# Attention's first operands requested after the sixth chunk instead of the fourth, and three expert matrices loaded one stage later

## The chip, the cores and the metric

The kernel runs on one core of a Trainium2 chip. The metric is the device time of one execution in microseconds (us), median over runs. The core has five engines with instruction streams of their own: TensorE (PE) for matrix products, VectorE (DVE), ScalarE (ACT), GpSimd (POOL), and SyncE (SP), which here only waits on semaphores and requests transfers. Sixteen DMA engines carry the transfers.

## The reference, cut to what matters

One transformer block on x of shape (2, 2048, 256): attention with 16 heads of 16 columns, then a feed-forward part in which each token goes to one of 8 experts. Both parts have a modulated layer norm before and a gate behind.

```
mod = (silu(c) @ wmod).reshape(2, 6, 1, 256)           # sa, ca, ga, sb, cb, gb
h = layernorm(x) * (1 + ca) + sa
x = x + ga * attention(h, W_qkv, W_o)                   # 16 heads, causal, linear position bias
h = layernorm(x) * (1 + cb) + sb
e = argmax(h @ Wg + bg)                                 # one of 8 experts per token
x = x + gb * (gelu(h @ W1[e] + b1[e]) @ W2[e] + b2[e])  # 256 -> 1024 -> 256
```

## The kernel before, in words

Four stages follow one another. At the end of each, all engines wait for each other.

**Projection (`stage_qkv`).** The 4096 tokens are taken in NCH = 8 chunks of 512, the first CPB = 4 of which are the first sequence. For chunk n, DVE normalizes (`norm`), PE transposes (L838), ACT modulates (L740), PE multiplies with W_qkv: NF = 4 products for queries and keys (L873, unit u = 4n + f) and then the values (L890). ACT copies each unit from PSUM into the buffer `parts[u % 4]` (L784), DVE adds the second half of its split (L713, semaphore `part2`), and SP writes the buffer to the DRAM tensor `qk_rows` with two transfers of 128 KB (L557, semaphore `parts_out[u % 4]`). There are four `parts` buffers, so ACT may fill the buffer for unit u only when the write of unit u - 4 has landed:

```
if u >= NPARTS:
    act.wait_ge(parts_out[u % NPARTS], 32 * (u // NPARTS))
```

For each chunk SP requests, in the order of the code: x of chunk n + 2 (`xt`, L551), the eight writes (L557), up to three raw expert matrices of 1 MB (`RAW_LOADS`, L542; ACT sums their squares for a scale), and, behind the fourth chunk only, the operands of attention's first round (`load_round`, L407). Ahead of the latter SP waits until the writes of the first four chunks have landed. A round is four heads of one sequence. Its operands are 14 transfers: 12 of 128 KB from `qk_rows` into 16 partitions each, and 2 of 24 KB. All of SP's transfers use one queue.

**Attention (`stage_attention`).** Eight rounds in an order that a planner in the program writes out. Round 1's operands are requested at its start, and each later round's when its buffer is free.

**Mix (`stage_mix`).** Per tile of 128 tokens: output projection, residual sum into `x1_rows` (DRAM), layer norm, gate, choice of the expert. POOL scatters the normalized tokens into `sorted_h` (DRAM), sorted by expert, with 32 indirect transfers (L1675), 16 tiles behind. SP loads the second expert matrices `w2p[:, e]` (1 MB each, L1348), `W2_IN_MIX` = 6 of them spread over the chunks, the last two right behind the sixth, which falls to the last chunk. Then it waits for `tails_set` and requests eight transfers that put filler rows behind each expert's tokens (L1377). The stage ends when these and the scatters have landed.

**Experts (`stage_experts`).** 23 slots (SLOTS) of 256 or 128 tokens of one expert. SP loads a slot's rows `ht` and biases `b1c` (`load(i)`, L1739 and L1743), two slots ahead. PE does `up(i)` (L1822) and, one slot later, `down(i - 1)` (L1837, L1844). The first `up` waits until all eight second matrices are there (`g.w2_in`), though only `down` reads them.

Of the kernel before, what the change touches and what calls it, by code (L numbers as in the profile page):

```python
# [21 lines left out]
CPB = S // CH  # L22
# [5 lines left out]
E, F = 8, 1024  # L28
# [4 lines left out]
SLOTS = WIDE + E - 1  # L33
# [36 lines left out]
C_TILE = C_REGION + E  # L70
C_SLOT = C_TILE + SLOTS + 2
C_END = C_SLOT + SLOTS + 2
HALF_END = 3 * P + P // 2


# [354 lines left out]
def stage_qkv(nc, g):  # L430
    with ExitStack() as ctx:
# [76 lines left out]
        with nc.Block() as block:  # L508
            @block.sync
            def _(sp):  # L510
# [35 lines left out]
                for n in range(NCH):  # L546
                    b, c = n // CPB, n % CPB
                    if n + 2 < NCH:

                        sp.wait_ge(normed, n + 1)  # L550
                        sp.dma_start(xt[:, n % 2, :, :], x_v[n + 2]).then_inc(x_in[n % 2], 16)  # L551
                    for f in range(NF):
                        u = n * NF + f

                        sp.wait_ge(part2, u + 1)
                        for z in range(2):
                            sp.dma_start(  # L557
                                g.qk_rows[b * NG + (f % 2) * 2 + z, f // 2, :, :, c * CH:(c + 1) * CH]
                                .rearrange("s r t -> r s t"),
                                parts[z * 64:(z + 1) * 64, u % NPARTS, :, :]).then_inc(parts_out[u % NPARTS], 16)  # L560
                    if n == 1:
                        tables()
                    for m in RAW_LOADS.get(n, ()):
                        load_raw(m)
                    if n == CPB - 1:

                        for i in range(NPARTS):
                            sp.wait_ge(parts_out[i], 32 * len(range(i, CPB * NF, NPARTS)))
                        sp.wait_ge(tables_out, 16 * TABLES)
                        load_round(sp, g, 0, 0)  # L570
# [697 lines left out]

def stage_mix(nc, g):
    with ExitStack() as ctx:
        sb, pb, sem = open_stage(nc, ctx)
# [49 lines left out]
        region = g.const[:, C_REGION:C_REGION + E]  # L1323

        MIX, NORM, SCALED, TURN, GATE, SCATTER = 1, 2, 3, 6, 7, 4 * TPC
        W2_IN_MIX = 6
        CHOSEN, PLACED = 6, 4
        COUNT = TPC + GATE + 6

# [3 lines left out]
        with nc.Block() as block:  # L1333
            @block.sync
            def _(sp):
# [6 lines left out]

                def load_x(n):
                    sp.dma_start(x1[:, n % NX, :, :], x_v[n]).then_inc(x_in[n % NX], 16)

                def load_weights(e):

                    sp.dma_start(g.w2p[:, e, :, :, :].rearrange("p s k n -> p s (k n)"), g.w2_rows[e]  # L1348
                                 ).then_inc(g.w2_in, 16)

                load_at(0)
                load_x(0)
# [4 lines left out]
                for n in range(NCH):  # L1357
                    if n + NX - 1 < NCH:
                        if n:

                            sp.wait_ge(x1_out[(n - 1) % NX], 16 * ((n - 1) // NX + 1))
                            sp.wait_ge(scaled, TPC * n)
                        load_x(n + NX - 1)

                    sp.wait_ge(x1_ready, TPC * (n + 1))
                    sp.dma_start(x1_v[n], x1[:, n % NX, :, :]).then_inc(x1_out[n % NX], 16)
                    if n + NAT < NCH:
                        load_at(n + NAT)
                    for e in range(n * W2_IN_MIX // NCH, (n + 1) * W2_IN_MIX // NCH):
                        load_weights(e)  # L1370

                for e in range(W2_IN_MIX, E):
                    load_weights(e)
                sp.wait_ge(tails_set, 1)
                for e in range(E):
                    r = sp.value_load(tails[0:1, e:e + 1], min_val=e * REGION, max_val=e * REGION + NTOK)
# [308 lines left out]
def stage_experts(nc, g):  # L1685
    with ExitStack() as ctx:
# [42 lines left out]
        with nc.Block() as block:  # L1729
            @block.sync  # L1730
            def _(sp):
                def load(i):

                    u = i % 2
                    if i >= 2:
                        sp.wait_ge(x_lo, i - 1)
                        sp.wait_ge(g_done, FC * (i - 1))
                    r = sp.value_load(g.start[0:1, i:i + 1], min_val=0, max_val=FILL)  # L1738
                    sp.dma_start(ht[:, u, 0:TILES[i], :],  # L1739
                                 g.sorted_h[bass.ds(r, TILES[i] * P), :].rearrange("(n p) d -> p n d", p=P)  # L1740
                                 ).then_inc(h_in[u], 16)
                    e = sp.value_load(g.expert[0:1, i:i + 1], min_val=0, max_val=E - 1)
                    sp.dma_start(b1c[:, u, :], g.b1_cols[bass.ds(e, 1)].rearrange("a p n -> p (a n)")  # L1743
                                 ).then_inc(h_in[u], 16)

                load(0)
                sp.wait_ge(zeroed, 1)
                sp.dma_start(b2s[0:3], g.b2_rows.rearrange("s (e n) -> s e n", e=E)).then_inc(b2_in, 16)
                for i in range(1, SLOTS):
                    load(i)  # L1750
                for u in range(2):
                    sp.wait_ge(h_in[u], 32 * len(range(u, SLOTS, 2)))
# [47 lines left out]
            def _(pe):  # L1800
# [28 lines left out]
                def down(i):  # L1829

                    e = pe.value_load(g.expert[0:1, i:i + 1], min_val=0, max_val=E - 1)
                    if i == 0:
                        pe.wait_ge(b2_set, 1)
                    for n in range(TILES[i]):
                        if i:
                            pe.wait_ge(y_copied, FIRST[i - 1] + n + 1)
# [11 lines left out]

                turn_in(0)
                pe.wait_ge(ones_set, 2)  # L1850
                pe.wait_ge(g.w2_in, 16 * E)
                for i in range(SLOTS):
                    up(i)
                    if i + 1 < SLOTS:
# [207 lines left out]
```

## Time and profile before

| what | value |
|---|---|
| median of 3 runs (lowest, highest) | 1274.6 us (1272.77, 1275.13) |
| the profiled execution's own time | 1272.95 us |
| its span, first to last instruction | 1271.2 us |
| mean granted TensorE clock | 0.938 of full speed |
| PE, DVE, ACT, POOL busy | 89%, 74%, 69%, 41% of the span |
| bytes moved by the DMA queue that SP uses | 105.29 MB of 119.60 MB |

The shares are averages over four stages with different limits, so they don't say what a change in one stage is worth; the rows below are therefore taken stage by stage. "Idle before" in a row is time in which the engine did nothing just before that instruction, and the arrow names what ended it.

### The profile page before, as it was taken

To read this page: it belongs to the slowest core of one execution; us is meant where nothing else is said; L and a number is where in the kernel's file an instruction comes from. 1 tells how busy PE (TensorE), PEld (TensorE's weight loads), DVE (VectorE), ACT (ScalarE), POOL (GpSimd) and SP (SyncE) were. 2 spreads that over 40 slices of the span, in tenths; PEclk is the share of its full clock that TensorE was granted. 3 is DMA by queue.
4 is the path that set the end of the run, shared out by engine and by line. 5 is a ranking of instruction groups with operands and counts; after the bars stand their busy time and mean duration, and the time that the engine had idled before them with its cause. 6 is when DMAs were issued, how large, how long until landed. Compare 5 with 4: busy or idle time off the path is not lost. (4 is left out here: it accounts for less than half of the span.)

```text
span 1271.2 us, 26492 instructions
## 1 busy us (share of the span) xinstructions
PE 1128.6 (89%) x9355; PEld 556.3 (44%) x9355; DVE 945.0 (74%) x1571; ACT 874.2 (69%) x1774; POOL 525.4 (41%) x859
## 2 busy tenths in 40 slices
PE   7887588899999999999999999999699089999995
PEld 4544222232332333333333333322287069999874
DVE  5645689898899998999999998990088446666653
ACT  3665245588788888888888888887465056666663
POOL 3000024365566656656746631101038514444432
PEclk9997678899899999999999999998799589999998
DMA  9895701133123142241241130000299712222210
GB/s 307 278 310 157 167 5 39 38 75 58 68 66 100 43 86 79 67 83 55 72 94 43 54 59 10 2 10 9 71 290 332 200 39 71 73 74 66 62 43 6
DMA packets 96194, 119.60 MB, mean 94 GB/s; under 512 B 30197, under 2 KB 79609, under 8 KB 94846
## 3 DMA queue, kind: packets, MB, share of 16 engines
q1 hardware_dynamic: 90786, 105.29, 30.4%
q0 software_dynamic: 5280, 12.61, 3.1%
q8 instruction: 79, 1.29, 0.4%
q14 instruction: 49, 0.40, 0.1%
HBM read 82.36 MB, written 37.07 MB: 94 GB/s over the span
## 5 line engine op out<-in xcount | busy, mean ns | idle before, releaser
L1166 DVE TENSOR_REDUCE part<-ps_s 128x2 f32<-128x1024 f32 (+2 forms) x576 | 636.5, 1158 | 63.6 <-PE ps_s L1031 42.4
L1128 ACT ACTIVATE pr<-ps_w 128x512 f32<-128x512 f32 (+2 forms) x1152 | 579.3, 578 | 139.1 <-PE ps_w L1056 132.2
L1056 PE MATMUL ps_w<-qh,kh 53*128 53x512 f16 (+3 forms) x1280 | 333.7, 358 | 21.8 <-DMA qh<-mrow 12.7
L1076 PE MATMUL ps_o<-pr,vall 128*32 128x512 f32 (+3 forms) x2560 | 308.2, 556 | 0.3
L1031 PE MATMUL ps_s<-kh,qh 51*128 51x512 f16 (+3 forms) x1280 | 269.1, 363 | 28.1 <-DVE part L1166 22.2
L1056 PEld LDWEIGHTS ps_w<-qh,kh 53*128 53x128 f16 x1280 | 96.7, 95 | 278.5 <-ACT pr L1128 225.0
L1211 POOL TENSOR_SCALAR_AFFINE_SELECT pr<-pr 128x512 f32<-128x512 f32 x128 | 80.2, 637 | 201.3 <-ACT pr L1128 200.4
L1249 POOL TENSOR_SCALAR wst<-wst,ffn 128x256 f32<-128x256 f32 x128 | 118.4, 925 | 100.6 <-ACT pr L1128 99.1
L1877 ACT ACTIVATE ge<-ps,b1c,ffn 128x256 f32<-128x256 f32 (+1 forms) x184 | 86.7, 520 | 81.0 <-PE ps L1822 81.0
L1900 DVE SCALAR_TENSOR_TENSOR gp<-ge,ffn,gp 128x512 f16<-128x512 f32 (+1 forms) x92 | 62.0, 673 | 92.7 <-ACT gp L1880 92.7
L1822 PE MATMUL ps<-hp,w1p 128*128 128x256 f16 (+1 forms) x1104 | 118.1, 262 | 5.8 <-DVE hp L1892 5.6
L1031 PEld LDWEIGHTS ps_s<-kh,qh 51*128 51x128 f16 x1280 | 66.1, 94 | 128.7 <-DVE part L1166 94.5
L1822 PEld LDWEIGHTS ps<-hp,w1p 128*128 x1104 | 99.5, 99 | 22.8 <-issue 8.1
L1844 PE MATMUL ps_y<-w2p,gp 128*128 x936 | 108.0, 273 | 0.0
L1844 PEld LDWEIGHTS ps_y<-w2p,gp 128*128 128x128 f16 x936 | 90.8, 98 | 11.0 <-issue 0.2
L1076 PEld LDWEIGHTS ps_o<-pr,vall 128*32 128x32 f32 x2560 | 51.8, 109 | 87.8 <-issue 65.3
L1039 PE MATMUL ps_s<-mask_h,half_b 64*128 64x128 bf16 (+1 forms) x1024 | 71.9, 207 | 0.0
L1760 POOL TENSOR_TENSOR held<-held 128x1 f32<-128x1 f32 x78 | 16.0, 206 | 133.4 <-DVE ys L1937 115.1
L1039 PEld LDWEIGHTS ps_s<-mask_h,half_b 64*128 64x128 bf16 x1024 | 56.7, 98 | 17.9 <-issue 0.9
L1880 ACT ACTIVATE gp<-ge,ffn 128x512 f16<-128x512 f32 (+1 forms) x92 | 60.4, 657 | 3.0
L873 PE MATMUL ps_q<-hT,wqkv 128*128 128x512 f32 x128 | 56.9, 596 | 3.7 <-ACT hT L740 3.7
L713 DVE SCALAR_TENSOR_TENSOR parts<-ps_q,scale,parts 128x512 f16<-128x512 f32 x32 | 23.6, 749 | 37.5 <-ACT parts L784 37.2
(224 smaller groups left out, 1114.6 us busy)
## 6 DMA issues: line engine op xcount, KB each, us to landing
w1p<-in_w_dram SPq DMA_DIRECT2D x8, 1024.0 KB, 8.6
w1p<-in_w SPq DMA_DIRECT2D x8, 1024.0 KB, 10.0
qk_rows<-parts SPq DMA_DIRECT2D x64, 128.0 KB, 3.2
wst<-in_w_dram SPq DMA_DIRECT2D x16, 512.0 KB, 4.2
wst<-in_w SPq DMA_DIRECT2D x16, 512.0 KB, 3.5
w_rows<-parts SPq DMA_DIRECT2D x16, 512.0 KB, 3.3
w2p<-w_rows SPq DMA_DIRECT2D x8, 1024.0 KB, 9.2
qh<-qk_rows SPq DMA_DIRECT2D x48, 128.0 KB
```

Source lines behind the costliest of these rows:

```text
L1031: mm = nc.tensor.matmul(ps_s[:, buf, j // 2, at:at + n], qh[r % 2][row:row + R_MAX, j % 2, q0:q0 + P], kh[r % 2][row:row + R_MAX, j % 2, i ...
L1039: mm = nc.tensor.matmul(ps_s[:, buf, j // 2, at:at + P - first], g.half_b[row:row + 64, half, :], g.mask_h[row:row + 64, half * P:half * P ...
L1056: mm = nc.tensor.matmul(ps_w[:, bank, n * w:(n + 1) * w], kh[r % 2][row:row + R_ALL, j % 2, kb * P:(kb + 1) * P], qh[r % 2][row:row + R_AL ...
L1076: mm = nc.tensor.matmul(ps_o[HW * j:HW * (j + 1), col:CH], vall[:, b * (S // P) + kb, at:at + HW], pr[:, (r * NS + s) % NPR, j, col:CH], s ...
L1128: nc.scalar.activation(pr[:, gs % NPR, j:j + h, col:CH], ps_w[:, n % NW, 0:h * w].rearrange("p (h q) -> p h q", h=h), ACT.Exp, scale=exp_s ...
L1166: nc.vector.tensor_reduce(into, ps_s[:, at % 2, :, 0:h * n].rearrange("p b (h k) -> p b h k", h=h), AX.X, ALU.max).then_inc(s_read, 1)
L1211: nc.gpsimd.affine_select(block_, block_, [[0, G], [1, P]], ALU.is_ge, 0.0, base=0, channel_multiplier=-1).then_inc(masked, 1)
L1249: nc.gpsimd.tensor_scalar(piece, piece, scale, None, ALU.mult).then_inc(split, 1)
L1822: mm = nc.tensor.matmul(ps_1[:, bank % NB1, f % Q, 0:TILES[i] * P], g.w1p[:, bass.ds(e, 1), w, k, cols].rearrange("p a n -> p (a n)"), hp[ ...
L1844: mm = nc.tensor.matmul(ps_y[:, n, 0:D], gp2[:, i % 2, h, f, n * P:(n + 1) * P], g.w2p[:, bass.ds(e, 1), w, f, :].rearrange("p a n -> p (a ...
L1877: nc.scalar.activation(ge[:, f, 0:w], ps_1[:, bank % NB1, f % Q, 0:w], ACT.Gelu, bias=b1c[:, i % 2, f:f + 1], scale=scale_of(S_UP)).then_i ...
L1900: nc.vector.scalar_tensor_tensor(gp2[:, i % 2, 1, at, 0:w], ge[:, at, 0:w], scale_of(S_G), gp2[:, i % 2, 0, at, 0:w], ALU.mult, ALU.subtra ...
```

## The change

Two things move on SP's queue, and one wait moves on PE. No work is added or taken away.

- `load_round(sp, g, 0, 0)` stands behind chunk n = CPB + 1 = 5 (the sixth) instead of n = CPB - 1 = 3 (the fourth), with the waits ahead of it.
- `W2_IN_MIX` goes from 6 to 5. The mix stage loads five second matrices, one each behind chunks 1, 3, 4, 6 and 7 (before: one behind 1, 2, 3, 5 and 6, and three behind 7). The last three are requested by the experts' stage behind the rows of slots 0 and 1.
- PE's wait for all eight second matrices stands ahead of the first `down` instead of the first `up`.

```diff
+W2_IN_MIX = 5
...
-                    if n == CPB - 1:
+                    if n == CPB + 1:
                         for i in range(NPARTS):
                             sp.wait_ge(parts_out[i], 32 * len(range(i, CPB * NF, NPARTS)))
                         sp.wait_ge(tables_out, 16 * TABLES)
                         load_round(sp, g, 0, 0)
...
+def load_second(sp, g, e):
+
+    sp.dma_start(g.w2p[:, e, :, :, :].rearrange("p s k n -> p s (k n)"), g.w2_rows[e]).then_inc(g.w2_in, 16)
...
-        W2_IN_MIX = 6
...
                     for e in range(n * W2_IN_MIX // NCH, (n + 1) * W2_IN_MIX // NCH):
-                        load_weights(e)
-
-                for e in range(W2_IN_MIX, E):
-                    load_weights(e)
+                        load_second(sp, g, e)
+
                 sp.wait_ge(tails_set, 1)
...
-                for i in range(1, SLOTS):
+                load(1)
+                for e in range(W2_IN_MIX, E):
+                    load_second(sp, g, e)
+                for i in range(2, SLOTS):
                     load(i)
...
                     if i == 0:
                         pe.wait_ge(b2_set, 1)
+                        pe.wait_ge(g.w2_in, 16 * E)
...
-                pe.wait_ge(g.w2_in, 16 * E)
```

In the projection stage SP's row of requests around the fourth chunk was as follows before: the last write of that chunk, the three raw matrices, the round's operands, then the fifth chunk. In these rows `in_w_dram` and `in_w` are the raw first and second expert matrices, landing in the memory of `w1p`.

```order
L557 DMA qk_rows<-parts 64x2x512
L542 DMA w1p<-in_w_dram 128x2x1024 [waits raw_squared]
L542 DMA w1p<-in_w 128x8x256 [waits raw_squared]
L542 DMA w1p<-in_w_dram 128x2x1024 [waits raw_squared]
L407 DMA qh<-qk_rows 16x2x2048 [waits parts_out3,parts_out2,tables_out,parts_out1,parts_out0]
L407 DMA qh<-qk_rows 16x2x2048 x2
L407 DMA kh<-qk_rows 16x2x2048 x3
L407 DMA kh<-pos_rows 3x4096
...
L551 DMA xt<-in_x 128x4x256 [waits normed]
L557 DMA qk_rows<-parts 64x2x512 [waits part2]
```

In the changed kernel the same requests stand two chunks later on SP, between the sixth chunk's last write and the seventh chunk's first (lines there are one higher).

```order
L558 DMA qk_rows<-parts 64x2x512 [waits part2]
L558 DMA qk_rows<-parts 64x2x512
L408 DMA qh<-qk_rows 16x2x2048 [waits parts_out3,parts_out2,tables_out,parts_out1,parts_out0]
L408 DMA qh<-qk_rows 16x2x2048 x2
L408 DMA kh<-qk_rows 16x2x2048 x3
L408 DMA kh<-pos_rows 3x4096
...
L558 DMA qk_rows<-parts 64x2x512 [waits part2]
```

So what stands right behind the round's requests is the seventh chunk's first write, where before it was x and then the fifth chunk's first write; no raw matrix stands right ahead of them any more. At the end of mix SP's row was this before: the writes of the residual sum and the second matrices, then the fillers.

```order
L1366 DMA x_rows<-x 128x4x256 [waits x1_ready]
L1348 DMA w2p<-w_rows 128x4096
L1366 DMA x_rows<-x 128x4x256 [waits x1_ready]
L1348 DMA w2p<-w_rows 128x4096 x3
L1376 TENSOR_LOAD tails [waits tails_set]
```

In the changed kernel SP requests the three matrices in the experts' stage, behind the second slot's rows and biases and ahead of the third slot's.

```order
L1737 DMA ht<-sorted_h 128x2x257
L1740 TENSOR_LOAD expert
L1740 ISA x2
L1741 ISA
L1741 DMA b1c<-in_b_cols 128x8
L1274 DMA w2p<-w_rows 128x4096 x3
L1736 TENSOR_LOAD start [waits g_done,x_lo]
```

They moved past the eight filler transfers and the end of the mix stage, and the third slot's rows now stand behind them.

## Rows read from the trace of the kernel before

**Rows 1.** Busy time: stretch, length, PE, PEld, DVE, ACT, POOL, clock, DMA, GB/s.

```profile
0.00:135.00 135.00, 106.96 (x350) 63.78 (x350) 75.07 (x233) 69.60 (x127) 11.60 (x23) 0.94 0.82 254
```

**Rows 2.** Waits, 55 to 137 us: total us, times, longest us.

```profile
ACT parts L784 <- DMA qk_rows<-parts: 12.9, 2, 11.6
```

**Rows 3.** ACT by time (start, us): chunks' first copies, one second.

```profile
62.31 0.69 ACT L784 ACTIVATE parts<-ps_q,scale 128x512 f16<-128x512 f32 x1 [1.28 <-DMA qk_rows<-parts]
75.44 0.69 ACT L784 ACTIVATE parts<-ps_q,scale 128x512 f16<-128x512 f32 x1 [1.04 <-PE ps_q L873]
99.17 0.69 ACT L784 ACTIVATE parts<-ps_q,scale 128x512 f16<-128x512 f32 x1 [11.64 <-DMA qk_rows<-parts]
113.30 0.69 ACT L784 ACTIVATE parts<-ps_q,scale 128x512 f16<-128x512 f32 x1 [2.03 <-PE ps_q L873]
124.93 0.69 ACT L784 ACTIVATE parts<-ps_q,scale 128x512 f16<-128x512 f32 x1 [3.72 <-PE ps_q L873]
126.87 0.69 ACT L784 ACTIVATE parts<-ps_q,scale 128x512 f16<-128x512 f32 x1 [1.25 <-PE ps_q L873]
```

**Rows 4.** SP's requests by time, with the us each took.

```profile
74.43 2.31 SPq L542 DMA_DIRECT2D w1p<-in_w_dram  x1
78.12 1.26 SPq L407 DMA_DIRECT2D qh<-qk_rows  x3
...
84.63 7.86 SPq L557 DMA_DIRECT2D qk_rows<-parts  x8
```

**Rows 5.** DVE in order of time: the fifth chunk's last unit.

```profile
84.15 0.75 DVE L713 SCALAR_TENSOR_TENSOR parts<-ps_q,scale,parts 128x512 f16<-128x512 f32 x1 [0.86 <-ACT parts L784]
```

**Rows 6.** PE by time: transposes behind the wait; attention's first product.

```profile
104.49 1.97 PE L838 MATMUL ps_t<-const,xn 128*128 128x128 f32 x8 [10.81 <-DVE xn L594]
135.29 0.29 PE L1031 MATMUL ps_s<-kh,qh 51*128 51x128 f16 x4 [1.57 <-PEq L508]
```

**Rows 7.** Busy time, columns as in rows 1: the wait; a later round.

```profile
95.00:100.00 5.00, 0.00 (x0) 0.00 (x0) 0.11 (x1) 0.83 (x2) 0.00 (x0) 0.60 1.09 344
105.00:110.00 5.00, 5.00 (x17) 4.28 (x16) 1.87 (x4) 5.00 (x10) 0.00 (x0) 0.54 0.45 108
469.00:471.00 2.00, 1.93 (x22) 0.59 (x19) 2.00 (x3) 1.86 (x5) 0.81 (x2) 1.00 1.02 131
```

**Rows 8.** That round's first request; DMA busy tenths, 462 to 482.

```profile
463.51 1.27 SPq L407 DMA_DIRECT2D qh<-qk_rows  x3
DMA  0000079999998999989999999995498989898410
```

**Rows 9.** Another round, 279 to 299 us; lone writes, 100 to 112.

```profile
279.84 1.26 SPq L407 DMA_DIRECT2D qh<-qk_rows  x3
DMA  0003999798999998999999989948210000000016
qk_rows<-parts SPq DMA_DIRECT2D x8, 128.0 KB, 2.4
```

**Rows 10.** Mix: PE's waits for a DMA, 914 to 992; busy time (rows 1).

```profile
PE ps_i L1392 <- DMA at<-att_rows: 9.0, 1, 9.0
992.00:993.00 1.00, 0.00 (x0) 0.00 (x0) 0.93 (x4) 0.00 (x0) 0.69 (x2) 0.50 0.14 53
```

**Rows 11.** End of mix, start of experts: SP, POOL, PE by time.

```profile
976.90 2.15 SPq L1348 DMA_DIRECT2D w2p<-w_rows  x3
992.71 9.33 SPq L1377 DMA_DIRECT2D sorted_h<-filler  x8
1003.18 0.96 POOL L1675 DMA_INDIRECT sorted_h<-h,slots  x1 [0.30 <-issue]
1018.34 0.36 SPq L1743 DMA_DIRECT2D b1c<-in_b_cols  x1
1038.78 0.27 PE L1837 MATMUL ps_y<-b2s,one 128*128 x1
```

**Rows 12.** Landing of the eight second matrices, from request.

```profile
DMA to landing us min/median/max: 5.9/9.2/14.9
```

More of the change, by code:

```diff
@@ L1344, in load_x @@
                     sp.dma_start(x1[:, n % NX, :, :], x_v[n]).then_inc(x_in[n % NX], 16)
-                def load_weights(e):
-                    sp.dma_start(g.w2p[:, e, :, :, :].rearrange("p s k n -> p s (k n)"), g.w2_rows[e]
-                                 ).then_inc(g.w2_in, 16)
                 load_at(0)
```

## Prediction

> **What bounds the kernel now.** I looked first at the busy time of the projection stage [rows 1]: 135 us, in which no engine is the bound throughout, since PE is busy for 107 and the DMA engines for 0.82 of it. So I asked the list of waits for its second half [rows 2]. One wait stands out: ACT's copy into `parts` waited 12.9 us in two pieces for writes to `qk_rows`, 11.6 of it at once. PE's transposes behind it waited 10.81 us for DVE's normalized tokens [rows 6]. The order of time on ACT shows where [rows 3]. The first copies of the fourth and fifth chunks start at 62.31 and 75.44, 13.13 us apart. The sixth chunk's starts at 99.17, 23.73 us later, after 11.64 us of waiting for a write. By then the whole stage stands: neither PE nor ACT did anything from 95 to 99 us, and DVE nothing before its 0.11 us [rows 7].
>
> Which write? The copy of unit 20 needs the write of unit 16, the fifth chunk's first. SP requested that one at 84.63, behind the 14 transfers of round 0 that it began to request at 78.12, and these behind three raw matrices, the last at 74.43 [rows 4]. The queue was full: at 95 to 100 us the DMA engines were busy all the time. The fourth chunk's units had the same three raw matrices ahead of their writes and no round, and there ACT waited for nothing but PE (the row at 75.44). Another chunk earlier the raw matrices cost 1.28 us (the row at 62.31). So the round's operands, not the raw matrices, make the long wait.
>
> From the end of the wait the stage is paced by PE. The seventh chunk's first copy comes 14.13 us after the sixth's, the eighth's 11.63 us after that, and attention's first product at 135.29 [rows 6]. The 14.13 is long, since PE had idled 10.81 us: the granted clock fell to 0.60 on the mean of 95 to 100 us and was 0.54 at 105 to 110 [rows 7], mostly the lower of its two levels, 1.2 GHz, instead of 2.4.
>
> **The change part by part.** *The round leaves its old place.* Unit 20 is then due one pace after unit 16, at 75.44 + 13.13 = 88.57, instead of 99.17: 10.60 us earlier. It still waits about 1.04 us for PE, which is why this is less than the 11.64. If the raw matrices cost it what they cost the fourth chunk, 1.28 us, the gain is 11.64 - 1.28 = 10.36. That is the lower bound of this term.
>
> *The clock stays up.* Without the idle stretch the sixth chunk should take 13.13 us, not 14.13: 1.00 us more, or nothing if the long chunk had another cause. Together the eighth chunk's first copy could start 11.60 us earlier, at 113.33.
>
> *The round's new place.* Unit 23's split ends at 84.15 + 0.75 + 13.13 = 98.03 (unit 19's end [rows 5] plus one pace). SP then requests its two writes. Eight of these took 7.86 us with their waits [rows 4], so about 1 each at most: the round's first request stands at about 99.2. The wait for the first four chunks' writes is long met there. The 14 requests and the one for x took 84.63 - 78.12 = 6.51 us [rows 4], so unit 24's writes are requested by 105.7, although the unit is ready earlier. They lie behind the round in the queue. Without other traffic ahead, a round of the attention stage keeps the DMA engines busy from its first request at 463.51 to about 475.3 and from 279.84 to about 293 (the tenths are 0.5 us each) [rows 8, 9]: 11.8 and 13.2 us. So the operands are through at 111.0 to 112.4. A chunk's write alone lands 2.4 us after its request [rows 9]. Put behind the operands in full, unit 24 lands at 113.4 to 114.8. ACT wants it at 113.33 for unit 28: a wait of 0.1 to 1.5 us in the last chunk. The next copy has 1.25 us of idle time for PE ahead of it (the row at 126.87) that covers most of this. Unit 25's write lies behind unit 24's and may add some tenths. I take 0.4 us of loss. Bounds: nothing if the round goes as fast as SP asks for it (6.51 us); and, if the landing takes as long as it did before with the raw matrices ahead (99.17 - 78.12 = 21.05 us), unit 24 lands at 99.2 + 21.05 = 120.3, 6.9 us late, of which 1.25 is covered: 5.7 us of loss.
>
> The Trainium skill, page "SBUF — State Buffer", section "Door 1: The DMA port swizzle", says that a transfer's rate goes by the ports that its partitions reach, and gives 104 GB/s for partitions 0 to 15. Each of the 12 large transfers fills 16 partitions. At that figure 12 x 131 KB would take an estimated 15.1 us, unit 24 would land at 99.2 + 15.1 + 2.4 = 116.7, 3.4 us late, 2.1 us of that would be lost, and the time would be 1263.5 us on the profiled execution's base. The trace does not agree in the size: 131 GB/s in the middle of a round [rows 7], as if neighbouring transfers overlapped, and the measured 11.8 to 13.2 us decide.
>
> Does attention then wait for the operands? They are through at 112.4 at the latest by the sum above, 11 us before attention would start at 135.29 - 11.2 = 124.1. No cost.
>
> *The second matrices leave the mix stage's end: nothing.* Three were requested there at 976.90 [rows 11], but by 992 to 993 us the DMA engines were busy for only 0.14 of the time [rows 10]. The eight fillers are requested from 992.71 on, because SP waits for `tails_set`, and POOL issues scatters one by one up to 1003.18. What ends the stage thus starts on an empty queue already. Bounds: 0, and a gain of one scatter's step, 0.96 + 0.30 = 1.3 us, if some single engine still had a scatter waiting behind a matrix. The other five only change their places between the chunks; PE's list there has no wait for a transfer but the stage's first [rows 10], so that hides.
>
> *They arrive in the experts' stage: nothing.* Behind slot 1's biases (request at 1018.34) SP would ask for three transfers in 2.15 us as before, until about 1020.9. The slowest of the eight landed 14.9 us after its request, the median 9.2 [rows 12]: 1035.8 at the latest. The first `down` starts at 1038.78 [rows 11], so PE's moved wait has 3 us to spare even then. In between stand PE's first two `up`, which hide it. If the cover is gone, each us later than 1038.8 costs one. The two slots' rows that these need are requested ahead. The wait at the first `up` holds nothing today, since the matrices landed by 976.90 + 2.15 + 14.9 = 994.
>
> **Sum.** -10.60 - 1.00 + 0.4 + 0 + 0 = -11.2 us. Against the profiled execution's own 1272.95 us that is 1261.75. The median of the runs shown is 1.65 us higher and would give 1263.4. I say 1262.6, between the two. A measurement of this kernel can tell about 0.2%, 2.5 us, from no change.
>
> **The rivals.** (a) *The wait comes back in the last chunk.* The queue is in order, and the same kind of write again stands right behind the round. For it: the 0.1 to 1.5 us above are already at the edge, and the round's rate is from another stage. Against it: no raw matrix and no x stand ahead there, and in the last chunk no transposes and no norm hang on the copy, since PE needs only `part2` of the chunk before. At the upper bound the gain is 11.6 - 5.7 = 5.9: 1267 us on the profiled base, 1268.7 on the median's. 10%.
>
> (b) *The mix stage also gets shorter.* The 1.3 us above: 1260.4 on the profiled base. Against it, the 0.14. 8%.
>
> (c) *The raw matrices made the wait, and moving the round changes nothing.* Then unit 20 still starts near 99 and the time stays at 1273 to 1275. Against it, the row at 75.44. 3%.
>
> (d) *Slower: the last matrices hold the first `down`.* Three MB that land behind slot rows, gathers and PE's instruction loads. It decides against the change only when they land more than 11.2 + 2.5 = 13.7 us after 1038.8, which is 32 us after their request, more than twice the longest landing. The time would be over 1275. 4%, together with anything that I do not see.
>
> The likeliest, with only a small wait left, has 75%. Faster by over 0.2% are the likeliest, (a) and (b), 93%; same 3%, slower 4%. The range reaches from (b) to (a): 1259.5 to 1268.5 us.
>
> **What would show it.** Right: ACT's copy of unit 20 starts near 88.6 with no long wait for `qk_rows`; the granted clock stays at 1.00 through the sixth and seventh chunks; the round's first request stands near 99 and attention's first product near 124; a wait of at most 1.5 us before unit 28. The stretch from there to mix's last scatter, and from there to the first `down`, is as long as before. Wrong: an ACT wait of several us for `qk_rows` in the eighth chunk (a); a first `down` that waits for `w2p` (d); a shorter time from POOL's last scatter to the first rows of the experts' stage (b).

## The result, and the profile after

| | before | changed |
|---|---|---|
| median of 6 executions each (lowest, highest) | 1273.16 us (1266.95, 1275.13) | 1255.95 us (1254.48, 1262.47) |
| ratio of changed to before | | 0.9893, 95% interval [0.9868, 0.9918] |
| profiled execution, its own time | 1272.95 us | 1261.1 us |
| its span | 1271.2 us | 1259.4 us |
| its mean granted clock | 0.938 | 0.946 |

The changed kernel is faster by 1.1%. The forecast for the profiled execution, 1261.75 on a base of 1272.95, is a ratio of 0.9912 and lies inside the interval. The median, 1255.95, lies below the low end of the forecast range, 1259.5, while the profiled execution is inside it. How much of that is the change and how much is scatter between executions is taken up below, in the sum and in the last section.

First the busy time by stretch, of the changed kernel; the columns are those of [rows 1].

```profile
0.00:125.00 125.00, 104.53 (x350) 61.63 (x350) 74.92 (x233) 69.61 (x127) 11.45 (x23) 0.99 0.89 274
95.00:100.00 5.00, 4.52 (x25) 3.71 (x24) 3.06 (x7) 4.91 (x9) 0.00 (x0) 1.00 0.37 101
105.00:110.00 5.00, 4.79 (x18) 2.29 (x18) 4.59 (x17) 2.51 (x6) 0.00 (x0) 1.00 1.04 135
```

The first 125 us now hold all 350 matrix products that took 135 us in [rows 1]. The stretch from 95 to 100 us, in which PE did nothing [rows 7], holds 4.52 us of PE, and the clock is 1.00 there and at 105 to 110. PE's total shrank from 106.96 to 104.53 us for the same 350 products, since hardly any of them runs at the lower clock any more.

Then ACT in order of time, the first copies of the fourth to the eighth chunk (units 12, 16, 20, 24 and 28) and one more, as in [rows 3].

```profile
64.07 0.69 ACT L785 ACTIVATE parts<-ps_q,scale 128x512 f16<-128x512 f32 x1 [3.19 <-DMA qk_rows<-parts]
...
77.20 0.69 ACT L785 ACTIVATE parts<-ps_q,scale 128x512 f16<-128x512 f32 x1 [1.04 <-PE ps_q L874]
...
90.61 0.69 ACT L785 ACTIVATE parts<-ps_q,scale 128x512 f16<-128x512 f32 x1 [1.30 <-DMA qk_rows<-parts]
...
103.74 0.69 ACT L785 ACTIVATE parts<-ps_q,scale 128x512 f16<-128x512 f32 x1 [1.04 <-PE ps_q L874]
...
116.41 0.69 ACT L785 ACTIVATE parts<-ps_q,scale 128x512 f16<-128x512 f32 x1 [4.77 <-DMA qk_rows<-parts]
117.32 0.69 ACT L785 ACTIVATE parts<-ps_q,scale 128x512 f16<-128x512 f32 x1 [0.23 <-PE ps_q L874]
```

Unit 20 starts at 90.61 instead of 99.17, and the 11.64 us ahead of it are 1.30. The pace from there to unit 24 is 13.13 us, where it was 14.13. A new idle time of 4.77 us stands before unit 28.

SP's requests and PE's products around the round's new place and the stage's end, by time:

```profile
101.52 1.38 SPq L408 DMA_DIRECT2D qh<-qk_rows  x3
...
107.72 17.19 SPq L558 DMA_DIRECT2D qk_rows<-parts  x16
```

```profile
109.06 1.09 PE L839 MATMUL ps_t<-const,xn 128*128 128x128 f32 x8 [0.21 <-DVE xn L595]
109.99 3.62 PE L891 MATMUL ps_v<-wqkv,hT 128*128 128x256 f32 x16
...
120.54 3.62 PE L891 MATMUL ps_v<-wqkv,hT 128*128 128x256 f32 x16
125.75 0.29 PE L1032 MATMUL ps_s<-kh,qh 51*128 51x128 f16 x4 [1.59 <-PEq L509]
```

PE's transposes wait 0.21 us for normalized tokens, not 10.81, and attention's first product stands at 125.75 instead of 135.29 [rows 6]: 9.54 us earlier.

The end of mix and the start of the experts' stage, SP and PE by time, against [rows 11]:

```profile
980.12 9.29 SPq L1375 DMA_DIRECT2D sorted_h<-filler  x8
...
1005.62 0.36 SPq L1741 DMA_DIRECT2D b1c<-in_b_cols  x1
1006.02 1.59 SPq L1274 DMA_DIRECT2D w2p<-w_rows  x3
1017.00 0.41 SPq L1737 DMA_DIRECT2D ht<-sorted_h  x1
```

```profile
1026.51 0.60 PE L1809 MATMUL ps_x<-const,ht 128*128 128x128 f32 x4
1026.94 0.27 PE L1839 MATMUL ps_y<-b2s,one 128*128 x1
```

The three matrices are requested behind slot 1's biases, 20.9 us before the first `down`, whose row has no idle time ahead of it.

The stages of all profiles, from the starts of their rows: attention from its first product to its last transposes, mix from its first product to the experts' first transposes, and from there to the first `down`. From the first `down` to the end every profile takes 232.3 to 232.5 us. The ratio is to the kernel before on the same chip, in turn with it; e1 to e4 shared one chip (kernel before: median 1267.08 of 18 executions), e5 to e8 another (1270.42 of 23), e9 to e11 a third (1269.43 of 16).

| kernel | ratio, 95% interval | first product | attention | mix | to `down` |
|---|---|---|---|---|---|
| before | 1 | 135.29 | 773.35 | 98.80 | 21.66 |
| changed | 0.9893 [0.9868, 0.9918] | 125.75 | 770.28 | 98.86 | 22.33 |
| e1: the round alone | 0.9906 [0.9875, 0.9938] | 124.32 | 766.02 | 98.91 | 22.71 |
| e2: the matrices alone | 0.9998 [0.9972, 1.0024] | 135.03 | 763.71 | 97.70 | 21.81 |
| e3: round behind the seventh | 0.9919 [0.9889, 0.9950] | 126.88 | 764.98 | 97.54 | 21.92 |
| e4: the changed kernel again | 0.9922 [0.9895, 0.9950] | 124.38 | 765.02 | 104.13 | 22.05 |
| e5: before, seven buffers | 0.9961 [0.9938, 0.9984] | 133.72 | 764.44 | 98.73 | 22.57 |
| e6: round at attention's start | 0.9989 [0.9961, 1.0017] | 140.16 | 763.76 | 98.82 | 22.24 |
| e7: two matrices behind the fifth | 0.9869 [0.9837, 0.9902] | 125.04 | 764.73 | 97.63 | 21.81 |
| e8: five matrices at old places | 0.9876 [0.9849, 0.9903] | 125.10 | 766.84 | 98.47 | 21.40 |
| e9: x first, seven buffers | 0.9949 [0.9931, 0.9966] | 127.71 | 770.98 | 100.07 | 22.21 |
| e10: x first, four buffers | 1.0015 [0.9999, 1.0031] | 135.61 | 771.22 | 102.65 | 22.26 |
| e11: changed, seven buffers | 0.9906 [0.9879, 0.9934] | 123.86 | 766.26 | 99.11 | 22.26 |

### The profile page after: what moved, and what is told of

Same layout as the page of the kernel before. It is cut to its first block and busy times, and to the rows that moved or that the text cites. A ratio compares the mean times of both kernels' runs of the same rounds, so it can differ in the third digit from the quotient of the medians.

```text
span 1259.4 us, 26492 instructions
## 1 busy us (share of the span) xinstructions
PE 1123.2 (89%) x9355; PEld 553.6 (44%) x9355; DVE 944.5 (75%) x1571; ACT 873.8 (69%) x1774; POOL 526.1 (42%) x859
## 5 line engine op out<-in xcount | busy, mean ns | idle before, releaser
L1040 PEld LDWEIGHTS ps_s<-mask_h,half_b 64*128 64x128 bf16 x1024 | 56.4, 97 | 17.5 <-issue 0.4
```

The source lines that it names most:

```text
L1040: mm = nc.tensor.matmul(ps_s[:, buf, j // 2, at:at + P - first], g.half_b[row:row + 64, half, :], g.mask_h[row:row + 64, half * P:half * P ...
```

## Experiments

The theory of the forecast: SP's queue is served in order, so what the projection stage needs soon comes some 10 us late when it stands behind the round, and the round costs nothing where nothing urgent stands behind it. Rivals: the raw matrices make the wait; the gain comes from the second matrices; it is a matter of the four `parts` buffers.

**Which part of the change (e1, e2).** e1 is the kernel before with the round moved, e2 the changed kernel with the round back at its old place.

```diff
e1, against before
-                    if n == CPB - 1:
+                    if n == CPB + 1:
e2, against changed
-                    if n == CPB + 1:
+                    if n == CPB - 1:
```

> Only the round's requests move to behind the sixth chunk; the second matrices stay in the mix stage. Theory (the whole gain comes from the projection stage): attention's first product at 125 to 126.5 us as in the changed kernel, mix and experts as long as before, ratio to before 0.987 to 0.993. Rival (the second matrices' move gives what lies beyond the 9.5 us of the projection stage, some 4 us): ratio 0.9925 or above, and the time 3 to 4 us over the changed kernel's.

> Only the second matrices and PE's wait for them move; the round stays behind the fourth chunk. Theory: nothing, ratio 0.998 to 1.002; ACT still waits 10 to 12 us for a write at the sixth chunk, attention's first product stays at 134 to 136 us, 98.8 us from mix's first transpose to the experts' first, no wait for w2p at the first down. Rival (the mix stage or the experts get shorter by it): ratio 0.995 to 0.997 and one of the two stages 3 to 4 us shorter.

ACT's copy of unit 20, of e1 and then of e2:

```profile
89.21 0.69 ACT L784 ACTIVATE parts<-ps_q,scale 128x512 f16<-128x512 f32 x1 [1.22 <-DMA qk_rows<-parts]
```

```profile
99.31 0.69 ACT L785 ACTIVATE parts<-ps_q,scale 128x512 f16<-128x512 f32 x1 [10.36 <-DMA qk_rows<-parts]
```

e1 has all of the gain, 0.9906, and e2 none, 0.9998 [0.9972, 1.0024]. On one chip the first product goes from 135.03 (e2) to 124.32 (e1), 10.7 us. The gain is the round's, and the matrices' part is less than the timing tells apart from nothing.

**The changed kernel again, on that chip (e4).**

> The changed kernel itself beside the three others on one chip. Theory: attention's first product at 125 to 126.5, ratio 0.985 to 0.993, equal to the kernel with the round alone. If the stretch at the end of attention (32nd round of rows to the last transpose), 2.2 us shorter in the one profile, is shorter by a chance of the granted clock, it comes out between the two profiled values here, or at either; if the change makes it, it is short again in every profile with the round moved and long in those without.

The ratio is 0.9922 [0.9895, 0.9950], the first product at 124.38. Two things stand in this profile that its neighbours help to read. On ACT, unit 28 again has an idle time ahead of it:

```profile
115.05 0.69 ACT L785 ACTIVATE parts<-ps_q,scale 128x512 f16<-128x512 f32 x1 [5.31 <-DMA qk_rows<-parts]
115.97 0.69 ACT L785 ACTIVATE parts<-ps_q,scale 128x512 f16<-128x512 f32 x1 [0.23 <-issue]
```

e1, with the round at the same place, has none for a DMA. Its ACT rows:

```profile
113.97 0.69 ACT L784 ACTIVATE parts<-ps_q,scale 128x512 f16<-128x512 f32 x1 [3.72 <-PE ps_q L873]
115.91 0.69 ACT L784 ACTIVATE parts<-ps_q,scale 128x512 f16<-128x512 f32 x1 [1.25 <-PE ps_q L873]
```

Yet both start attention within 0.06 us of each other. The main reason is in the second of these fences: even without any late write, ACT idles 3.72 us before unit 28 until PE has its product, as it did in [rows 3]. An idle time is put down to what ended it, and the 5.31 and 4.77 hold those 3.72 us. How late the copy really was, one reads from the pace. From unit 24 to unit 28 it takes 11.63 us undisturbed (e1: 113.97 - 102.34; [rows 3] the same). In the changed kernel the copy was due at 103.74 + 11.63 = 115.37 and came at 116.41: 1.04 us late. The next copy's idle time shrank from 1.25 to 0.23 and took up 1.02 of it. From the seventh chunk's value products (109.99) to attention's first product it is 15.76 us, against 15.73 in e1 (from 108.59): the late write cost 0.03 us. In e4 the copy came later still, and 0.56 us of that was lost (worked out in the next section); e4 meets e1 all the same because its seventh chunk's value products had started 0.50 us sooner, at 108.09.

The other thing is a wait in the mix stage, on DVE for x of the last chunk, which makes this profile's mix the longest, 104.13 us:

```profile
955.79 0.42 DVE L1621 TENSOR_TENSOR x<-ps_a,x 128x256 f32<-128x256 f32 x1 [4.19 <-DMA x<-in_x]
```

A second matrix had been requested 1.8 us ahead of that x. Whether the matrices' new places between the chunks make such a wait was the question of e7 and e8.

**Other places for the matrices (e7, e8).** Both are the changed kernel with its five matrices of the mix stage elsewhere: two behind the fifth chunk, and the first five places of before.

```diff
-                    for e in range(n * W2_IN_MIX // NCH, (n + 1) * W2_IN_MIX // NCH):
e7
+                    for e in {1: (0,), 4: (1, 2), 6: (3,), 7: (4,)}.get(n, ()):
e8
+                    for e in {1: (0,), 2: (1,), 3: (2,), 5: (3,), 6: (4,)}.get(n, ()):
```

> The changed kernel with two second matrices instead of one behind the mix stage's fifth chunk, where the last chunk's x is requested next (none behind its fourth). Theory (the 4.2 us that the last chunk waited for x in one of the profiles come from the matrix right ahead of it in the queue): the last chunk's x lands 2 to 3 us later than behind one matrix, DVE waits 2 to 7 us for it at that chunk's first tile, and from mix's first transpose to the experts' first it is 100 to 106 us instead of 97.5 to 99. Rival (that wait was an accident of one execution): no wait for x, 97.5 to 99.

> The changed kernel with the mix stage's five matrices at their places of before (behind chunks 1, 2, 3, 5 and 6); round and last three matrices as changed. Theory: no wait for x in the last chunk, 97.5 to 99 us from mix's first transpose to the experts' first, attention's first product at 124 to 126, ratio to before 0.988 to 0.994, at or below the changed kernel's. Rival (places in mix don't matter): as the changed kernel within 1 us, with a wait for x now and then.

In e7 two matrices stand ahead of an x instead of one, and the mix stage took 97.63 us without that wait, as the rival of its expectation had it; the ratio is 0.9869. In e8 mix took 98.47. Nor did e2, e3, e11 or the first profile of the changed kernel show the wait. But e10 and e6 of the experiments below show it, 2.80 and 1.05 us long, for the seventh chunk's x, and their mix stage is that of the kernel before:

```profile
964.05 0.42 DVE L1623 TENSOR_TENSOR x<-ps_a,x 128x256 f32<-128x256 f32 x1 [2.80 <-DMA x<-in_x]
```

In all three a matrix had been requested right ahead of that x, and so it was in most profiles that have no such wait. A matrix ahead of x is thus not enough to make it, and it does not come from the new places; why it stands in three of the thirteen profiles is not known. The intervals of e7 and e8 overlap those of the changed kernel: no version here is shown to beat it.

**Other places for the round (e3, e6).** e3 is the changed kernel with the round one chunk later, behind the seventh. e6 is the kernel before with round 0 requested at attention's start, ahead of round 1.

```diff
e3, against changed
-                    if n == CPB + 1:
+                    if n == CPB + 2:
e6, against before
                         for i in range(NPARTS):
                             sp.wait_ge(parts_out[i], 32 * len(range(i, CPB * NF, NPARTS)))
                         sp.wait_ge(tables_out, 16 * TABLES)
-                        load_round(sp, g, 0, 0)
...
+                load_round(sp, g, 0, 0)
                 load_round(sp, g, 1, 1)
```

> As the changed kernel, with the round's requests behind the seventh chunk instead of the sixth, so that only the eighth chunk's writes stand behind them, for which no copy waits. Theory (the wait of 4.8 us left before unit 28 is again the round in front of unit 24's write): that wait is gone, unit 28's copy starts near 113, the operands are through 12 to 13 us after their request, near 123 to 125, and attention's first product starts at 123.5 to 125.5; 0 to 2 us faster than the changed kernel. Rival (the same transfer is then waited for at attention's start): the first product waits over 2 us for the operands and starts at 126 or later; no gain or a loss against the changed kernel.

> The kernel before with round 0 requested as attention's first transfers, ahead of round 1's, instead of behind the fourth chunk. Theory: no copy waits over 2 us for a write in the sixth chunk or later, the projection stage ends at 123 to 124.5 us, and attention's first product then waits for the whole round, 12 to 14 us: it starts at 136 to 139, ratio 1.000 to 1.006. That is the price of the round in the open. Rival (the projection stage is slowed by the raw matrices): a wait of 8 us or more stays in the sixth chunk and the first product starts at 145 or later.

PE's first product of attention, of e3 and then of e6:

```profile
126.88 0.40 PE L1032 MATMUL ps_s<-kh,qh 51*128 51x128 f16 x4 [3.41 <-DMA kh<-pos_rows]
```

```profile
140.16 0.40 PE L1031 MATMUL ps_s<-kh,qh 51*128 51x128 f16 x4 [17.06 <-DMA kh<-pos_rows]
```

In e3 the round was requested from 113.18 on and came 13.70 us later, 2.5 us after e1's start of attention; unit 28 waits for PE alone there. This is the rival of e3's expectation. One chunk later is too late for attention, though the total (0.9919) can't be told from the changed kernel's. In e6 nothing of the round stands in the projection stage, the raw matrices are where they were, and unit 20 came at 89.56:

```profile
89.56 0.69 ACT L783 ACTIVATE parts<-ps_q,scale 128x512 f16<-128x512 f32 x1 [1.37 <-DMA qk_rows<-parts]
```

Of its idle time of 1.37 us PE alone makes 1.04. So the raw matrices by themselves do not make the long wait. But they lengthen it when the round stands behind them, as the kernel before shows (columns of [rows 1]):

```profile
74.00:84.00 10.00, 9.79 (x35) 5.60 (x34) 5.66 (x17) 7.16 (x15) 0.00 (x0) 1.00 1.06 386
84.00:95.00 11.00, 8.44 (x23) 3.76 (x21) 2.07 (x5) 3.53 (x7) 0.00 (x0) 1.00 1.06 172
```

The round was requested from 78.12 on, but until 84 the DMA engines still moved 386 GB/s, the rate at which the matrices go, and only then did it fall towards that of a round. The write behind it landed 21.05 us after the round's first request, in the changed kernel 14.89. Had it taken 14.89 in the old place too, it would have landed at 93.01, an estimate, and unit 20 would have been 4.4 us late instead of 10.6. So some 6 us of the 10.6 seem to be what else stood in the queue: the three matrices ahead of the round, and one x of 512 KB between it and the write. No run has the round in its old place without the matrices. In e6 the round now lies in the open: requested from 124.50, landed 15.66 us later, attention 5 us later than in the kernel before and 1.2 us beyond what I expected. The time hardly moves against before (0.9989 [0.9961, 1.0017]); why the 5 us do not show in it is not settled.

The busy time of e6 in that gap shows how a round moves when nothing else runs (it is followed there by round 1):

```profile
128.00:133.00 5.00, 0.00 (x0) 0.00 (x0) 0.00 (x0) 0.00 (x0) 0.00 (x0) 0.50 1.03 127
133.00:138.00 5.00, 0.00 (x0) 0.00 (x0) 0.00 (x0) 0.00 (x0) 0.00 (x0) 0.50 1.07 134
```

The DMA engines are busy all the time, at 127 to 134 GB/s.

**What it is that stood behind the round (e5, e9, e10).** Two things did in the kernel before: the seventh chunk's x, and the fifth chunk's writes. e5 is before with seven `parts` buffers, so that ACT can do without the late write for three units more. e10 is before with the round one request later, behind that x. e9 is both together.

```diff
e5 and e9
-NPARTS = 4
+NPARTS = 7
...
-        wp2 = g.parts[:].rearrange("p b s n -> p (b s n)").rearrange("p (b s n) -> p b s n", b=2, s=2)
+        wp2 = g.parts[:, 0:4].rearrange("p b s n -> p (b s n)").rearrange("p (b s n) -> p b s n", b=2, s=2)
e9 and e10
                         sp.dma_start(xt[:, n % 2, :, :], x_v[n + 2]).then_inc(x_in[n % 2], 16)
+                    if n == CPB:
+                        for i in range(NPARTS):
+                            sp.wait_ge(parts_out[i], 32 * len(range(i, CPB * NF, NPARTS)))
+                        sp.wait_ge(tables_out, 16 * TABLES)
+                        load_round(sp, g, 0, 0)
...
-                    if n == CPB - 1:
...
-                        load_round(sp, g, 0, 0)
```

> The kernel before with seven parts buffers instead of four; the round stays behind the fourth chunk and nothing else moves. Theory (ACT's long wait is a wait for a buffer whose write stands behind the round): unit 20's copy needs unit 13's write, which landed long ago, so the wait of 10 to 12 us before it is gone; it starts one pace, 13.1 us, after unit 16's. At most some 2 to 3 us remain at unit 23, which needs unit 16's write, landing near 99. Attention's first product at 124 to 127 us, ratio 0.988 to 0.995. Rival (the queue is full and holds the stage through x, through the raw matrices or through SP, whatever the buffers are): the sixth or seventh chunk still stands for 8 us or more, and the first product stays at 132 to 136.

> The kernel before with its four parts buffers, and with the round behind the seventh chunk's x request. The fifth chunk's writes still stand behind the round. If the late write of unit 16 alone is enough for the whole stall, ACT waits 10 to 12 us for qk_rows before unit 20 as in the kernel before, the first product at 133 to 136 us, ratio 0.997 to 1.001. If the x was the true cause and the buffer wait only ran beside it, the wait shrinks below 4 us and the first product comes at 124 to 128 us, ratio below 0.993.

> The kernel before with seven parts buffers, and with the round requested behind the seventh chunk's x request instead of ahead of it (still ahead of the fifth chunk's writes). If the queue's order is the whole cause (everything that stands behind the round in it comes 10 us and more late, writes and x alike), nothing that the stage needs soon stands behind the round any more: no wait of over 3 us for qk_rows or xt in the projection stage, attention's first product at 124 to 126 us, the ratio to the kernel before 0.989 to 0.993. If the round itself slows the stage, for example because DMA engines are full and the x ahead of it is late as well, the first product stays at 130 us or later with a wait of 5 us or more, ratio above 0.995.

My theory for e5, that the late write is the whole cause, missed: the first product came at 133.72, not at 124 to 127, as its rival had it. DVE of e5, by time: the wait for a write is gone, and one for x has taken its place.

```profile
98.83 1.41 DVE L583 BATCH_NORM_STATS2 st<-xt 128x6 f32<-128x256 f32 x4 [8.29 <-DMA xt<-in_x]
```

ACT of e10: with x ahead of the round, the write alone makes the whole wait.

```profile
99.51 0.69 ACT L784 ACTIVATE parts<-ps_q,scale 128x512 f16<-128x512 f32 x1 [11.90 <-DMA qk_rows<-parts]
```

DVE, ACT and PE of e9: of both waits a rest is left.

```profile
91.62 1.40 DVE L583 BATCH_NORM_STATS2 st<-xt 128x6 f32<-128x256 f32 x4 [0.75 <-DMA xt<-in_x]
```

```profile
100.10 0.69 ACT L784 ACTIVATE parts<-ps_q,scale 128x512 f16<-128x512 f32 x1 [1.74 <-DMA qk_rows<-parts]
```

```profile
103.21 7.13 PE L873 MATMUL ps_q<-hT,wqkv 128*128 128x512 f32 x16 [3.09 <-ACT hT L740]
```

Either of the two is enough to hold the stage: attention starts at 133.72 with the x late, at 135.61 with the write late, and at 127.71 with the x ahead of the round and the write needed three units later, 7.9 us earlier than e10 on the same chip. My expectation for e9 was 124 to 126, so that was short by 1.7 us, and the ratio 0.9949 lies beyond the expected 0.993. The rest is the same queue: the write of unit 16 landed at 100.10 there (99.51 in e10, 99.17 before), 20.9 us after the round's first request at 79.22, and with seven buffers unit 23 still has to wait for it. The number of `parts` buffers thus decides which late transfer is waited for first (with the x out of the way, seven instead of four are worth the 7.9 us between e10 and e9); that the transfers are late is the queue's doing.

**Is the idle time before unit 28 on the path (e11)?** The changed kernel with seven buffers, in which that copy needs no late write.

```diff
e11, against changed: the lines of e5
```

> The changed kernel with seven parts buffers. If the changed kernel's wait of 4.7 to 5.3 us before unit 28 is off the path (PE's last products set the end of the stage), it goes and attention's first product stays at 124 to 125.7 us, ratio to the kernel before 0.987 to 0.994. If it costs what the forecast thought (all beyond the 1.25 us that PE idles), about 3.5 us come back: the first product at 120.5 to 122 us and 3 us less than the changed kernel, ratio near 0.988 or lower.

ACT of e11 at unit 28, and its first product of attention:

```profile
113.49 0.69 ACT L785 ACTIVATE parts<-ps_q,scale 128x512 f16<-128x512 f32 x1 [3.72 <-PE ps_q L874]
```

```profile
123.86 0.29 PE L1032 MATMUL ps_s<-kh,qh 51*128 51x128 f16 x4 [1.58 <-PEq L509]
```

The idle time is 3.72 us, for PE, and the first product stands at 123.86. From the value products at 108.12 to there it is 15.74 us, as in e1 and in the changed kernel. So the late write before unit 28 costs next to nothing in the changed kernel's profile, as the pace said, and removing it brought none of the 3.5 us that the rival of the expectation had.

## Why the prediction was right, and where it was off

**The round leaves its old place: right, 10.60 forecast.** In the changed kernel's profile unit 20 came 8.56 us earlier. The missing 2.04 us are not the change's: 1.76 us stood already before unit 12 (64.07 against 62.31, the latest and the earliest of all thirteen profiles), which the moved round can't reach, since its requests in neither kernel come before that; 0.28 is unit 20's own 1.30 us for a write instead of 1.04 for PE, inside the lower bound that I gave for the raw matrices. On one chip, e1 had unit 20 at 89.21, against 88.57 forecast, 10.10 us earlier than e2.

**The clock stays up: right to the digit, 1.00.** The sixth chunk takes 13.13 us at a clock of 1.00. The lower clock behind the stall was a cost of the stall: there 16 products that take 3.62 us elsewhere in the stage took 5.29.

```profile
106.25 5.29 PE L890 MATMUL ps_v<-wqkv,hT 128*128 128x256 f32 x16
```

**The round's new place: right, with a badly put sign.** The round was requested at 101.52, not 99.2, because the units before came 2.0 us late. The write behind it let ACT go on 14.89 us after that, where I had 14.2 to 15.6; the copy was 1.04 us late, where I had 0.1 to 1.5; and the next copy's 1.25 us covered it, as I said they would. I took 0.4 us of loss, and it was 0.03. In e4 the copy was late by 115.05 - 101.84 - 11.63 = 1.58 us, the next copy's idle time took up 1.02 of it, and 0.56 remained: from the value products at 108.09 to 124.38 it is 16.29 us against 15.73. In e7 and e8, with the copy 0.95 and 1.00 us late, nothing was lost. So the term has the right form, and the cover ends at about 1 us. What failed is my sign for rival (a), "an ACT wait of several us for `qk_rows` in the eighth chunk": 4.77 us stood there, and (a) had not come true. For the same reason "a wait of at most 1.5 us before unit 28" was not met as it stands: the 0.1 to 1.5 us were the copy's lateness, and 3.72 us of waiting for PE come on top. The sign had to be the copy's lateness against its pace.

The rate of the Trainium skill, page "SBUF — State Buffer", section "Door 1: The DMA port swizzle", gave an estimate of 17.5 us from request to landing. The trace had 14.89, and 127 to 134 GB/s for rounds alone in e6 instead of 104, so the choice of the measured rounds held.

**The raw matrices: right alone, too simple together.** e6 shows unit 20 late by 0.33 us with them alone (1.37 - 1.04), and e3, with them and no round there either, by nothing; rival (c) fell. But "the round's operands, not the raw matrices, make the long wait" leaves out that the round waited behind the matrices, most of some 6 us of the 10.6 by the estimate under e6. The gain did not hang on that, since the change takes the round away from both the matrices and the write.

**The second matrices: right within what can be told.** Mix took 98.86 us, before 98.80; the stretch to the first `down` 22.33, before 21.66, and over all profiles 21.40 to 22.71, with the longest in e1, where no matrix had moved. Rival (d) fell. Rival (b), a mix stage up to 1.3 us shorter, stays open: on the chip of e1 the kernels with moved matrices had 97.70 and 97.54 (and once 104.13, with the wait for x) against 98.91, on the next 97.63 and 98.47 against 98.73 and 98.82, on the third 99.11 against 100.07 and 102.65 (the latter with a wait for x), but the profiles of before and the changed kernel show no difference. One profile each and a timing of 0.9998 [0.9972, 1.0024] don't settle a size of 1 us.

**The sum.** -8.56 - 1.00 + 0.03 makes -9.53, and the first product came 9.54 us earlier (10.7 on one chip), against the -11.2 forecast. The span shrank by 11.8, so 2.3 us came from elsewhere: attention was 3.07 us shorter, mix 0.06 and the way to `down` 0.67 longer. That attention got shorter was no part of the forecast. Most of it lies in its last stretch and goes with the clock: near its end a row of PE (L1087 before) is still 10.4 us earlier (850.93 against 861.31), attention's last transposes 12.6 us (896.03 against 908.64). The busy time in between, of the kernel before and then of the changed one, taken 10.4 us earlier:

```profile
867.00:872.00 5.00, 5.00 (x37) 1.05 (x29) 0.00 (x0) 2.61 (x6) 1.37 (x3) 0.54 0.02 3
872.00:877.00 5.00, 4.74 (x22) 1.24 (x18) 0.00 (x0) 3.19 (x7) 0.00 (x0) 0.50 0.01 2
```

```profile
856.60:861.60 5.00, 5.00 (x39) 1.06 (x31) 0.00 (x0) 2.55 (x7) 1.39 (x3) 0.66 0.02 3
861.60:866.60 5.00, 4.60 (x30) 1.31 (x29) 0.68 (x2) 5.00 (x11) 0.00 (x0) 1.00 0.05 18
```

Before, the clock stayed near its lower level for both stretches, although PE was busy; in the changed kernel it came back in the second, which then held 30 products instead of 22. This is not the change's doing as far as the runs show: e2, with the round at its old place, had the shortest attention of all, 763.71 us. So the total agreed with the forecast partly by luck: a projection gain 1.7 us smaller in that profile, and 2.3 us from scatter on the other side. The ratio of the changed kernel was 0.9893 on one chip and 0.9922 on another (e4), and both intervals hold the forecast's 0.9912. That the median lies below the range has to do with the base: the three executions that I had of the kernel before, 1272.77 to 1275.13 us, are near the top of what it takes, as the last section shows. The range's low end was also badly put: it is said to be that of rival (b), which gives 1260.4, and no term gives 1259.5.

## What to carry to other kernels

A large transfer on an in-order queue is paid for by what stands behind it: before moving it, list the next requests on that queue with the time by which each is needed, loads and stores alike, and put it where the first urgent one behind it has more slack than the transfer lasts. An idle time in front of an instruction is named after the wait that ended last, so its whole length is not that wait's price; compare the instruction's start with its undisturbed pace, and then see how much idle time the next instruction has left. More buffers move such a wait only as far as the next thing in the same queue.

## What was not expected of the hardware

- **Busy DMA engines say little of the rate.** They were busy all the time at 127 to 134 GB/s with rounds alone (e6, above) and at 344 GB/s from 95 to 100 us in the kernel before [rows 7]. A busy share of 1 is thus no sign of how much the engines move.
- **What stood behind the round was late by the round and by all that stood ahead of it.** From the round's first request until the write behind it had landed and ACT went on, it took 21.05 us before, 19.7 in e2, 20.9 in e9 and 21.2 in e10, with raw matrices ahead in the queue. Without them it was 14.80 to 15.44 in the changed kernel, e4, e7 and e8; in e1 it was at most 13.85, since no copy waited for it there, and why it was faster is not known. The Trainium skill, page "DMA: Bandwidth & Descriptors", section "Queues, rings and completion order", says that each DMA engine takes a ring's descriptors in order; these runs agree.
- **Executions of one kernel differ by 13 us, along the granted clock.** The kernel before ran 57 times on the three chips of the experiments, from 1261.35 to 1274.80 us. The nine executions with a mean clock of 0.938 took 1271.33 to 1274.09, the one with 0.951 took 1261.35; a line through all falls by 0.76 us for each 0.001 of clock (correlation -0.87). The profiles show where such differences lie: e2's span is 11.0 us shorter than that of the kernel before, and attention, the same code in both, makes 9.6 of them. Part of a kernel's own clock is its stalls: from 90 to 113 us the clock was 0.70 before and 1.00 in the changed kernel, 23 x 0.30 / 1271 = 0.005 of the mean, most of the way from 0.944, the mean over those 57, to 0.950, the mean over the 33 executions of e1, e3, e4, e7, e8 and e11. What makes the rest vary from execution to execution is not settled here. It is larger than the range that I gave, whose base was three executions and one profile.
